# Transformer layer on 8 cores: maxima replicated by GpSimd, and the last chunk transposed by DMA

## The diff under test

Three things change. (1) A new GpSimd step "rp" copies the 8 maxima of a pair and chunk into m_rep, each 64 times, and nm uses m_rep as the stationary operand: 4 products of 128x128 that fill all 128 output partitions, where 8 products of 64 output partitions each stood. (2) In the last chunk the projection (now "pl") is begun over seven pairs, before the last pair's values are there, and ended with the eighth; the TensorE transposes and their ScalarE copies go, and DMA transposes, issued by SyncE behind the loads of the last weights, take their place, as in the other chunks. (3) The constants of order() are changed, and its model of the new steps is added, so the merged order of the whole program differs.

```diff
-    out += [("pk", a + t, hf) for t in range(3) for hf in range(2)]
-    out += [("pk", a + 3, 0), ("tr", a), ("pk", a + 3, 1), ("tr", a + 1), ("u3", 0), ("tr", a + 2),
-            ("g", 0), ("g", 1), ("g", 2), ("g", 3), ("tr", a + 3), ("u3", 1)]
+    rows = [(a + t, hf) for t in range(4) for hf in range(2)]
+    out += [("pl", tt, hf, n) for n in range(2) for tt, hf in rows[:2]]
+    out += [("pl", tt, hf, n) for tt, hf in rows[2:7] for n in range(2)]
+    out += [("pl", a + 3, 1, n) for n in range(2)] + [("u3", 0)] + [("g", n) for n in range(4)]
     for n in range(64):
+        if n == 8:
+            out.append(("u3", 1))
         out.append(("ql", n))
...
-AHEAD, CAP = 2250, 6250
-IDLE = {"ACT": 0.1, "DVE": 0.1, None: 0.0}
+AHEAD, CAP = 2250, 11000
+IDLE = {"ACT": 0.1, "DVE": 0.2, None: 0.0}
 WEIGHT = {
-    "tail": (600, 600, 600, 600),
+    "tail": (800, 700, 600, 600),
     "value": (400, 400, 400, 400),
-    "score": (700, 700, 700, 700),
-    "maximum": (500, 500, 500, 500),
-    "projection": (0, 0, 0, 0),
+    "score": (650, 650, 950, 650),
+    "maximum": (500, 500, 300, 500),
+    "projection": (-50, 0, -650, -500),
 }
...
+    m_rep = [alloc(stack, f"m_rep{i}", [128, CH], BF16) for i in range(2)]
...
             elif kind == "nm":
                 _, p, c = s
                 free(s)
-                e.wait_ge(s_m, mc_no[p, c])
+                n = index["rp"]["rp", p, c]
+                e.wait_ge(s_rp, n + 1)
                 for ii in range(4):
-                    for h in range(2):
-                        o, lo, r = 32 * p + 8 * c + 2 * ii + h, col(s) + 128 * ii, 64 * h
-                        mm = e.matmul(PU[r:r + 64, lo:lo + 128],
-                                      m_bf[:, o:o + 1].broadcast_to([128, 64]), I_bf[:, :],
-                                      start=True, stop=True)
+                    lo = col(s) + 128 * ii
+                    mm = e.matmul(PU[:, lo:lo + 128], m_rep[n % 2][:, 128 * ii:128 * ii + 128],
+                                  I_bf[:, :], start=True, stop=True)
                 mm.then_inc(s_unit, 1)
...
+            elif kind == "pl":
+                _, tt, hf, part = s
+                lo = col(s[:-1])
+                if part == 0:
+                    free(s[:-1])
+                    e.wait_ge(s_wp, 16)
+                e.wait_ge(s_o, 8 * LAST + 7 + part)
+                for p in (range(NP - 1), range(NP - 1, NP))[part]:
+                    o = 1024 * p + 512 * hf
+                    mm = e.matmul(PU[:, lo:lo + 512], q(p, 128 * tt, 128 * tt + 128),
+                                  wp16[:, o:o + 512], start=(p == 0), stop=(p == NP - 1))
+                if part == 1:
+                    mm.then_inc(s_unit, 1)
...
             elif kind == "u3":
-                e.wait_ge(s_ua, emptied["tr", 4 * LAST + 2 * half + 1])
+                for t in range(2 * half, 2 * half + 2):
+                    e.wait_ge(s_td[t], 16 * NCH)
...
+            elif kind == "rp":                                    # GpSimd
+                _, p, c = s
+                n, o = index["rp"][s], 32 * p + 8 * c
+                e.wait_ge(s_m, mc_no[p, c])
+                if n >= 2:
+                    e.wait_ge(s_unit, unit["nm", rp_of[n - 2][1], rp_of[n - 2][2]])
+                e.tensor_copy(m_rep[n % 2][:, :].rearrange("q (m w) -> q m w", w=64),
+                              m_bf[:, o:o + 8].unsqueeze(2).broadcast_to([128, 8, 64])).then_inc(s_rp, 1)
...
         for c in range(NCH):
-            for t in range(4 * (c < LAST)):
-                tt = 4 * c + t
-                e.wait_ge(s_n1, tt + 1)
-                e.dma_start_transpose(
...
+            if c < LAST:
+                transpose(c)
...
             if c == LAST:
                 e.wait_ge(s_unit, last_st)
                 for g in range(4):
                     e.dma_start(out=k_all[:, 4096 * g:4096 * g + 4096],
                                 in_=w12_16[128 * g:128 * g + 128, :]).then_inc(s_w3[g], 16)
+                transpose(c)                                      # the same four transposes
```

More of the change, by code:

```diff
@@ L34 @@
 BY_ACT = ("qk", "v", "cv", "st", "h", "tr", "g")
-BY_DVE = ("md", "mr", "ms", "mf", "nm", "vs", "u1", "q2", "pk", "u3", "v3")
-HALVED = ("cv",)
-ONE_BANK = ("qk", "v", "nm", "vs", "h", "pk", "u1", "q2", "u3", "g", "v3")
+BY_DVE = ("md", "mr", "ms", "mf", "nm", "vs", "u1", "q2", "pk", "u3", "v3", "pl")
+HALVED = ("cv", "pl")
+ONE_BANK = ("qk", "v", "nm", "vs", "h", "pk", "u1", "q2", "u3", "g", "v3", "pl")
 LAST = NCH - 1
@@ L121, in shape @@
         return "rows"
-    return "columns" if s[0] in ("av", "nm") else "whole"
+    return "columns" if s[0] == "av" else "whole"
 def pe_cols(s):
@@ L131, in pe_cols @@
         return 2 * width(s[2], s[3])
-    return {"h": 1024, "ql": 512, "g": 512, "v3": 1024, "tr": 1100, "md": 1536, "vs": 4000,
-            "nm": 1024, "mf": 512, "mr": 512, "ms": 256, "qe": 0}[k]
+    return {"h": 1024, "ql": 512, "g": 512, "v3": 1024, "tr": 1100, "md": 1536, "pl": 512 if s[-1] else 3584, "vs": 4000,
+            "nm": 512, "mf": 512, "mr": 512, "ms": 256, "qe": 0}[k]
 def drain_cols(s):
@@ L142, in drain_cols @@
             "mf": 2900, "nm": 1570, "vs": 1000, "tr": 2840, "u1": 1650, "q2": 1650,
-            "pk": 1650, "v3": 1650, "u3": 1650, "g": 1120}[k]
-AHEAD, CAP = 2250, 6250
-IDLE = {"ACT": 0.1, "DVE": 0.1, None: 0.0}
+            "pk": 1650, "pl": 1650, "v3": 1650, "u3": 1650, "g": 1120}[k]
+AHEAD, CAP = 2250, 11000
+IDLE = {"ACT": 0.1, "DVE": 0.2, None: 0.0}
 WEIGHT = {
-    "tail": (600, 600, 600, 600),
+    "tail": (800, 700, 600, 600),
     "value": (400, 400, 400, 400),
-    "score": (700, 700, 700, 700),
-    "maximum": (500, 500, 500, 500),
-    "projection": (0, 0, 0, 0),
+    "score": (650, 650, 950, 650),
+    "maximum": (500, 500, 300, 500),
+    "projection": (-50, 0, -650, -500),
 }
@@ L197, in ready @@
             old = 8 * s[2] + s[1] - NNM
-            r = got(("ms", s[1], s[2]))
+            r = got(("rp", s[1], s[2]))
             if old >= 0:
@@ L216, in ready @@
             return max(got(("e2", 7, s[1] // 4)), got(("ld", 2)), got(("xc", s[1])) - 4096)
+        if k == "pl":
+            return max(got(("e2", 6 + s[3], LAST)), got(("st", NP - 1, LAST, 15)), got(("ld", 2)),
+                       got(("xc", s[1])) - 4096)
         if k == "tr":
@@ L221, in ready @@
         if k == "u3":
-            return got(("tr", 4 * LAST + 2 * s[1] + 1))
+            return got(*[("td", 4 * LAST + 2 * s[1] + t) for t in range(2)])
         if k == "h":
@@ L228, in ready @@
         if k == "g":
-            return max(got(("u3", s[1] // 32)), got(("ql", s[1] - 16)) if s[1] >= 16 else 0.0)
+            done = [("u3", s[1] // 32)]
+            if s[1] in (8, 12):
+                done.append(("td", 4 * LAST + s[1] // 4))
+            return max(got(*done), got(("ql", s[1] - 16)) if s[1] >= 16 else 0.0)
         if k == "q2":
@@ L248, in follow @@
         k = s[0]
-        if k == "e1":
+        if k in ("ms", "nm"):
+            n = 8 * s[2] + s[1] + 2 * (k == "nm")
+            x = n % 8, n // 8
+            if ("ms",) + x in end and (n < 2 or ("nm", (n - 2) % 8, (n - 2) // 8) in end):
+                place(("rp",) + x, "POOL", end["ms", x[0], x[1]], 1600)
+        elif k == "e1":
             place(("e2",) + s[1:], "DVE", end[s], 1800)
-        elif k == "pk" and s[2] == 1:
+        elif k == "pk" and s[2] == 1 or k == "pl" and s[2:] == (1, 1):
             place(("l1", s[1]), "ACT", end["stats", s[1]], 1500)
@@ L261, in follow @@
         elif k == "n1":
-            late = 0 if s[1] < 4 * LAST else 16000 - 4000 * (s[1] % 4)
+            late = 0 if s[1] < 4 * LAST else 24000 - 5000 * (s[1] % 4)
             place(("nb", s[1]), "DVE", end[s] + late, 2900)
-            if s[1] < 4 * LAST:
-                place(("td", s[1]), "SP", end[s], 8000)
+            place(("td", s[1]), "SP", end[s], 8000)
         elif k == "l2":
@@ L356, in order @@
                 bank[b] = end[s]
-            if s[0] in ("pk", "v3"):
+            if s[0] in ("pk", "v3", "pl"):
                 busy["DVE"] += 1700 + 900 * s[2]
@@ L461, in build_nc @@
     s_m = sem("s_m")
+    s_rp = sem("s_rp")
     s_xs = sem("s_xs")
@@ L491, in build_nc @@
     n_of = {"ACT": 0, "DVE": 0}
-    index = {k: {} for k in ("st", "av", "sel", "e1", "nm", "l", "ms", "mr", "ql")}
+    index = {k: {} for k in ("st", "av", "sel", "e1", "nm", "l", "ms", "mr", "ql", "rp")}
     for s in steps:
@@ L514, in build_nc @@
     nm_of = {n: s for s, n in index["nm"].items()}
+    rp_of = {n: s for s, n in index["rp"].items()}
     mc_no = {s[1:]: n + 1 for s, n in index["ms"].items()}
@@ L886, in dve @@
                                        ALU.mult).then_inc(s_o, 1)
-            elif kind in ("pk", "v3"):
-                _, tt, hf = s
-                t, lo = tt % 4, col(s)
+            elif kind in ("pk", "v3") or kind == "pl" and s[3] == 1:
+                tt, hf = s[1:3]
+                t, lo = tt % 4, col(name)
```

(25 more changed lines are left out.)

## The computation

```python
def reference(x, w_qkv, w_proj, U1, V1, b1, U2, V2, b2):     # x: (8, 2048, 1024) f32
    x = layernorm(x + attn(x, w_qkv, w_proj))
    return layernorm(x + ffn(x, U1, V1, b1, U2, V2, b2))

def attn(x, w_qkv, w_proj):                                  # 16 heads of 64
    q, k, v = heads(einsum('btc,oc->bto', x, w_qkv))
    a = where(causal, einsum('bhqd,bhkd->bhqk', q, k) * 64 ** -0.5, -inf)
    a = clip(a, -100.0, 100.0)
    e = exp(a - max(a))
    p = e / (sum(e) + 1e-06) + 1e-08
    out = einsum('bhqk,bhkd->bhqd', p / sum(p), v)
    return einsum('btc,oc->bto', merge(out), w_proj)

def ffn(x, U1, V1, b1, U2, V2, b2):                          # rank 256, 4096 hidden
    return ((gelu((x @ U1) @ V1 + b1)) @ U2) @ V2 + b2
```

## Where the time went without the edit

| | us |
|---|---|
| median of 3 runs | 887.09 |
| lowest of the runs | 887.06 |
| the profiled execution, its own time | 886.2 |
| its span on the slowest core (core 1) | 884.4 |
| spans of the eight cores | 877.1 to 884.4 |
| TensorE (PE) busy, core 1 | 805.7 (91%) |
| VectorE (DVE) busy | 558.7 (63%) |
| ScalarE (ACT) busy | 515.9 (58%) |
| GpSimd (POOL) busy | 102.6 (12%) |

### One profiled run, no edit

The page is one execution under the profiler, slowest core; times in us unless marked ns, Lnnn a source line. Parts: engine busy times, 40 slices in busy tenths (PEclk is TensorE's granted clock), DMA queues, the critical chain, the costliest instruction groups (busy, mean ns, idle before and its releaser), DMA issues.

```text
span 884.4 us, 17777 instructions; the slowest of 8 cores (877.1 to 884.4 us)
## 1 busy us (share of the span) xinstructions
PE 805.7 (91%) x5696; PEld 309.2 (35%) x5696; DVE 558.7 (63%) x694; ACT 515.9 (58%) x748; POOL 102.6 (12%) x170
## 2 busy tenths in 40 slices
PE   2999999988999999989999899999989999988794
PEld 0444333433333333323333233333323323323482
DVE  2538767777566666686455788555567865655624
ACT  0432222355556575636788655778876576774685
POOL 4000000022001011310000131000002300004000
PEclk9999999998999999999999999999999999999997
DMA  8999605001000000720111342100123202005402
GB/s 123 168 169 130 80 8 89 1 3 24 1 1 1 1 2 1 239 37 14 49 49 49 119 132 36 49 27 23 49 99 126 52 13 80 17 21 189 174 1 96
DMA packets 22549, 56.20 MB, mean 64 GB/s; under 512 B 13888, under 2 KB 13888, under 8 KB 19392
## 3 DMA queue, kind: packets, MB, share of 16 engines
q0 software_dynamic: 2592, 17.83, 13.8%
q1 hardware_dynamic: 19872, 37.25, 13.3%
HBM read 61.36 MB, written 12.58 MB: 84 GB/s over the span
## 4 chain that ended last, share of the span: by engine, by line
PE 84%; issue 5%; DVE 4%; ACT 4%; DMA 2%; POOL 0%; DVEq 0%; SPq 0%; ACTq 0%; POOLq 0%
PE PU L567 13%; PE AVP L680 9%; PE PU L662 9%; PE PU L550 7%; PE PU L579 7%; PE AVP L685 6%; PE PU L745 6%; PE PU L666 6%; PE PU L721 5%; PE PU L733 5%; PE PU L618 2%; DMA wqk_bf<-wqk 2%; ACT pt L992 2%; PE PU L770 2%; PE AVP L783 2%
## 5 line engine op out<-in xcount | busy, mean ns | idle before, releaser
L992 ACT ACTIVATE pt<-PU 128x1024 bf16<-128x1024 f32 (+1 forms) x320 | 278.3, 894 | 128.5 <-PE PU L666 122.6
L849 DVE TENSOR_REDUCE mxs<-PU 128x2 f32<-128x1024 f32 x192 | 231.9, 1224 | 103.6 <-PE PU L550 97.2
L567 PE MATMUL PU<-x_bf,wqk_bf 128*128 128x512 bf16 x512 | 121.5, 384 | 18.6 <-DMA wqk_bf<-wqk 17.6
L680 PE MATMUL AVP<-pt,v_all 128*64 128x512 bf16 (+3 forms) x640 | 119.4, 372 | 10.0 <-DVE q_all L884 9.7
L662 PE MATMUL PU<-q_all,k_all 64*128 64x512 bf16 (+3 forms) x640 | 115.4, 356 | 11.9 <-DVE mxs L849 4.5
L1092 POOL TENSOR_SCALAR_AFFINE_SELECT pt<-pt 128x256 bf16<-128x256 bf16 x128 | 53.7, 424 | 625.5 <-ACT pt L992 625.1
L666 PE MATMUL PU<-negm,c 64*128 64x512 bf16 (+3 forms) x640 | 113.0, 349 | 0.0
L685 PE MATMUL AVP<-pt,ones 128*64 128x512 bf16 (+3 forms) x640 | 112.7, 354 | 0.0
L550 PE MATMUL PU<-k_all,q_all 64*128 64x512 bf16 (+3 forms) x576 | 92.3, 347 | 9.3 <-ACT pt L992 4.9
L567 PEld LDWEIGHTS PU<-x_bf,wqk_bf 128*128 128x128 bf16 x512 | 46.3, 99 | 79.5 <-issue 30.7
L662 PEld LDWEIGHTS PU<-q_all,k_all 64*128 64x128 bf16 x640 | 33.0, 93 | 117.2 <-issue 112.2
(11 more groups left out here) (94 smaller groups left out, 817.4 us busy)
## 6 DMA issues: line engine op xcount, KB each, us to landing
w<-w SPq DMA_DIRECT2D x12, 1024.0 KB, 4.9
xr<-xr SPq DMA_DIRECT2D x16, 512.0 KB, 4.9
out<-xr SPq DMA_DIRECT2D x16, 512.0 KB, 2.7
x_bf<-xc POOLq DMA_DIRECT2D x4, 1024.0 KB, 42.2
wqk_bf<-wqk POOLq DMA_DIRECT2D x8, 512.0 KB, 26.9
w<-w POOLq DMA_DIRECT2D x1, 4096.0 KB, 98.2
k_all<-w SPq DMA_DIRECT2D x4, 1024.0 KB, 11.3
wv_bf<-wv POOLq DMA_DIRECT2D x2, 1024.0 KB, 47.2
```

The costliest lines, as they stand in the source:

```text
L567: mm = e.matmul(PU[:, lo:lo + 512], wqk_bf[:, o:o + 128], x_bf[:, 4096 * c + 512 * cc:4096 * c + 512 * cc + 512], start=(cc == 0), stop=(c ...
L680: e.matmul(AVP[r:r + 64, 512 - w:512], v_all[:, o:o + 64], buf[:, 512 * h:512 * h + w], start=(j == 0), stop=(j == 4 * c + 3), skip_group_ ...
L849: e.reduce_max(partial(p)[:, :, ii, 2 + kc:3 + kc], both(s), axis=AX.X).then_inc(s_ud, 1)
L992: e.activation(pt[n % NPT][:, :].rearrange("q (h w) -> q h w", h=2)[:, :, 0:w], both(s, w), AF.Exp).then_inc(s_ua, 1)
```

## Measured

Run time went down by 1.3%.

The changed kernel takes 874.87 us (median; 874.33 to 875.29) against 887.08 us of the kernel before on the same chip: a ratio of 0.9869, 95% interval [0.9857, 0.9881]. The span of the slowest core falls from 884.4 to 872.5 us.

The account below looks back on a forecast made before the run. The prediction took TensorE's products to bound the middle, and a chain from the last pair's values to the FFN the last chunk. It summed 887.1 - 4.8 - 4 - 1.5 = about 877 us, range 868 to 885.

Parts of the forecast that it names:

- two savings of 8.8 us together: Middle and last chunk: 4.8 us from the broadcast's whole products, 4 us from the rebuilt end.
- a term set at 1.5 us: Middle: the new order of steps can give or cost a few us, counted as 1.5 us gained.
- The broadcast: Maxima products on TensorE: 4 whole for 8 half-wide, 0.35 us to 0.2, saving 0.15 us x 32 = 4.8 us.
- GpSimd's extra hop: GpSimd copy before negm: charged nothing, as GpSimd is 12% busy and the maxima run ahead of the scores.
- The way to slower that was feared: Copy delays scores 0.4 us in each of 32 rounds, 13 us, and transposes wait for weights: some 891 us.
- The end: Last chunk: 2.5 us before the projection plus some 2 us beyond, mostly swallowed by the DMA wait; 4 us counted.
- the 2.5 us: Last chunk: TensorE's idle time before the projection, to be filled by products over seven pairs, 2.5 us.

## Afterwards

### Why the prediction came out right, and which of its terms were wrong

The forecast was about 877 us, 10 us gained, and the kernel took 874.87, 12.2 us gained. The sum was right, its terms were not: two savings of 8.8 us together did not come, and a term set at 1.5 us brought 10.6. That the number came out is luck.

**The main cause: the new merged order of the middle, 10.6 us.** The change's new scheduler constants and its model of the new steps gave the engines another merged order of the same work. Ahead of the last value product of attention the median core gained 10.6 us (804.4 to 793.8 us), behind it nothing (76.2 and 76.5 us). With the old broadcast put back and the new order kept the kernel took 876.45 us, and with the old end put back 873.59 us; the gain stays without either. With the new broadcast alone, in the old order, the kernel took 890.62 us, 0.4% more than the kernel before. No run had the new order with both the old broadcast and the old end. The prediction counted 1.5 us for the order, "a few us" either way: that term was mis-sized by 9 us, and nothing in the rows that it read could have given it.

Three things in the two traces can account for most of the 10.6 us; this division is an estimate worked out from the traces, and one run speaks against its exactness (see below):

- Changes of TensorE's shape. The products use the array by row halves (scores), by column halves (values) or whole (projections). The order up to the last value product has 811 such changes before and 780 after, each 0.10 us: 3.1 us. The new broadcast alone in the old order raised the count by 23, 2.3 us, and that kernel was 3.8 us slower; waits for the GpSimd copy can be another 1.6 us of that. The Trainium skill, "TensorEngine Tiling (Array Packing)", section "Key Properties", says that changing the tiling mode drains TensorE; the trace agrees in that a change costs time, 0.10 us.
- The clock. Before, the first value product of a pair waited for the normalisation of the pair before, 9.7 us in four places, the longest 3.8 us; that one came with 6.8 us at 1.2 GHz on every core, the two of 2.84 us with 3.4 us each on five of the eight. After, these waits are 3.9 us on core 5, the longest 1.7 us. Time at the lower level ahead of the last value product is 18.8 us before and 10.2 us after (median of the cores). Half of the 8.6 us is lost time: 4.3 us. The cores of the kernel before bear out the half: the one with 6.8 us at 1.2 GHz reached the last value product's end at 800.1 us, one with 23.9 us at 808.9.
- Idle time. On core 5, compared with itself, TensorE was not busy for 54.6 us before and 52.9 us after: 1.7 us.

That makes 9.1 us; 1.5 us of the 10.6 stay unassigned. The same prices put the kernel with the new constants alone 6.6 us ahead of the one before at that point (35 fewer changes, 10.3 us less at 1.2 GHz, 2.0 us more idle time), and 4.3 us were measured. So they are good to about 2 us, and the count of changes does not rank orders: that kernel has the fewest, 776.

**The broadcast: 4.8 us were forecast, under 1 us came.** The step that failed: "in columns the 8 half-wide products stand against 4 whole ones", so 0.35 us would become 0.2. The 8 products of 64 output partitions run two at a time, one in each column half. The trace shows it: the next step starts as little as 0.22 us after the first of the 8 products of 128 columns, which is 512 columns at 2.4 GHz and not 1024. The 4 whole products also need 512 columns, and the last broadcast held TensorE for 0.32 us against 0.35. Summed over 32 broadcasts, 10.38 us stand against 10.47, and in the new order with either form, 10.3 us (whole) against 11.1 (median of the cores). The second half of the step, that the changes of shape would go, is wrong too: a whole product between scores is itself two changes, and put into the old order the whole products made 23 changes more. The Trainium skill, "TensorE: Matmul & The Clock Gate", section "Part 3: Packing small matmuls — row/col tiling", says that small products placed in different tiles of the array run at the same time; the rows agree, with 8 half-wide products as quick as 4 whole ones.

**GpSimd's extra hop: charged nothing, which holds for the new order alone.** The copy of the maxima takes 0.609 us, 32 times. In the new order TensorE waits for none of them, and the old broadcast without the copy is no faster there (876.45 us). In the old order TensorE waited 1.6 us for it in three places, and with the old constants on the new model 3.6 us in one. The way to slower that was feared, 0.4 us in each round, did not come.

**The end: 4 us were forecast, none came.** The step was that products over seven pairs fill the 2.5 us of idle time ahead of the projection, and that the DMA transposes, queued behind the weights, land at 829 us, 20 us behind the last value product (808.9). The products did fill it, and the transposes did stand behind the 4 MB of weights. But by that reading u3, the FFN's first product, would start no earlier than before (827.6), so the 2.5 us could not reach the end, and yet they were counted. And both costs were larger: u3 started 21.4 to 23.4 us behind the last value product (18.7 with the old end), TensorE stood 8.32 us before it on the slowest core, and then ran at 1.2 GHz for 13 us, for which the sum has no term. The gain of 2.5 us, the freed ScalarE copies and the second half of u3 inside the FFN's long run were all given back. With two of the four loads put behind the transposes, nothing else changed, the time from the last value product to the end fell from 76.5 to 67.7 us and the kernel to 867.14 us. So the place of the transposes in the DMA queue cost 8 us of what the new end can give. With the old constants on the new model the loads were issued 14 us ahead of the transposes instead of 6 to 7; there the transposes landed after 3.0 to 4.3 us without any change of the queue. The Trainium skill, "DMA: Bandwidth & Descriptors", section "Queues, rings and completion order", says that a DMA engine takes the descriptors of a ring in their order; the trace agrees, with 13.1 us to landing behind the loads and 3.1 without them.

**What is not settled.** Why this order is better is read from counts, and no order was made with fewer changes or shorter waits and all else equal. The new constants alone gave 882.18 us, and the whole change with the old constants 898.02 us, so the constants fit one model of the steps and can't be read as better in general. The 20 us that the old constants lose in the middle on the new model are only partly traced: 14.6 us more idle time, 11.9 us more at 1.2 GHz, and 3 us of projection moved ahead.

### What to carry to other kernels

When a diff retunes a list scheduler, the new order can outweigh every local saving in it, in both directions (882 us from the new constants alone, 898 us from everything but them, 875 us from both): widen the range for it, and compare the two traces at a landmark such as the last product of a stage before any term is believed. Price a product by the start of the next one and by whether its neighbours use the array in the same shape, not by the columns that it streams one after another. Ask of an added hop what it costs in the order at hand: the same copy cost nothing in one order, 1.6 us in another and 3.6 us in a third. Before transfers that a chain waits for are moved to a DMA queue, look at what is issued to that queue ahead of them: one change of order was worth 8 us here, about half of it hidden in the clock.

### What the runs showed of the hardware beyond what was expected

- A change between row halves, column halves and whole array costs TensorE 0.10 us; at 811 changes that is about 80 us of the kernel's span of 884.4 us.
- The same wait of 2.84 us was followed by 3.4 us at 1.2 GHz on five cores and by full clock on three; the 8.32 us ahead of u3 by about 13 us of 1.2 GHz.
- A DMA transpose landed after 3.0 to 4.3 us where 4 MB of loads had been issued 14 us ahead of it on the same queue, and after 11.1 to 13.1 us (the first of four) where it was 6 to 7 us.
- The GpSimd copy of 8 values to 512 columns on 128 partitions took 0.609 us each time, with hardly any spread (0.609 to 0.616 us).
